# A four-layer graph network on one core: add the residual earlier on VectorE, move the idle matmuls, square product over 128 rows

## The edit

- New tables `START` and `TURN`, so a new order on every engine. On DVE the last residual of g-2 now follows `h_low` of g directly, ahead of the gate sums, the second residual and the statistics of g-1. `acc_start` of g (L1184) comes between `cell_zh` and `cell_end` of g-2. The adjacency copy, now a strand, comes after `qk`; the scaling of the normalized rows of g-1 follows the key rows. The gate sums of the input are a strand too, and keep their place after the second `h_low`. On PE the last low tap of g-2 comes right ahead of the transposes of h1 of g-1.
- The 16 idle matmuls ahead of value product i = 1, for each graph from 1 on, become 14 for graph 1 alone. From graph 2 on, eleven stand ahead of `qk`, which waits for `kq_rows`.
- The square product reads 128 rows of `cols` and of `F[s][:, 2, :]` in place of four.

```diff
-START = (0.000, 132.248, 264.495, 396.735, 528.996, 661.212, 793.461, 925.711, 1057.960,
+START = (0.000, 132.727, 265.452, 398.178, 530.912, 663.636, 796.364, 929.092, 1061.821,
...
+    ("DVE", "gate_rows"): (862.115,),
+    ("DVE", "adjacency"): (880.343,),
...
-                    if i == 1 and g >= 1:
-                        busy(B[s][:, 0, :], 16)
+                    if i == 1 and g == 1:
+                        busy(B[s][:, 0, :], 14)
...
             def keys(g):
                 s = g % SLOTS
                 yield
+                if g >= SLOTS:
+                    busy(B[s][:, 0, :], 11)
                 pe.wait_ge(*after("kq_rows", g))
...
-                pe.matmul(B[s][0:AUG, 2, :], cols[0:ROWS5 - 1, CI["nq0"]:CI["nq0"] + AUG], F[s][0:ROWS5 - 1, 2, :],
+                pe.matmul(B[s][0:AUG, 2, :], cols[:, CI["nq0"]:CI["nq0"] + AUG], F[s][:, 2, :],
                           start=False, stop=True, skip_group_check=True).then_inc(S["aug_banked"], 1)
...
+            def gate_rows(g):
+                s = g % SLOTS
+                yield
+                dve.wait_ge(*own("normed", g, 2 * TILES - 1))
+                dve.tensor_scalar(F[s][:, 5, :], hN[s][:, :], 0.0, 0.5, ALU.max, ALU.mult).then_inc(S["h_half"], 1)
+                dve.wait_ge(*after("h_half", g))
+                gate_dots(s, 5, 1, 0, "gate_h")
+
+            def adjacency(g):
+                s = g % SLOTS
+                yield
+                dve.wait_ge(loaded["adjN"][s], (g // SLOTS) * 32 + 32)
+                dve.wait_ge(*after("hp_banked", g))
+                dve.tensor_scalar(AN[s][:, :, :], adjN[s][:, :, :], 0.0, None, ALU.not_equal)\
+                    .then_inc(S["adjacency"], 1)
...
-            in_order("DVE", weights, values, softmax, denominators, tile_copies, layer1, layer2, layer3)
+            in_order("DVE", weights, values, softmax, denominators, tile_copies, layer1, gate_rows, adjacency, layer2, layer3)
```

More of the change, by code:

```diff
@@ L80 @@
        "h": 2, "y_banked": 2, "residual": 4}
-START = (0.000, 132.248, 264.495, 396.735, 528.996, 661.212, 793.461, 925.711, 1057.960,
-          1190.209, 1322.458, 1454.707, 1586.956, 1719.206, 1851.455, 1983.704)
+START = (0.000, 132.727, 265.452, 398.178, 530.912, 663.636, 796.364, 929.092, 1061.821,
+          1194.549, 1327.277, 1460.006, 1592.734, 1725.462, 1858.190, 1990.919)
 TURN = {
-    ("SP", "transfers"): (0.000, 48.998, 85.288, 121.171, 225.497, 259.895),
-    ("Pool", "inputs"): (241.306, 244.836, 342.396),
-    ("Pool", "normalized"): (304.344, 305.393, 311.739, 312.427, 313.053, 315.215, 315.215, 317.181, 317.799,
[25 rows of a table removed]
-    ("Activation", "values"): (459.851, 468.485, 473.420, 477.167, 502.920, 505.854),
-    ("Activation", "weights"): (462.075, 466.894, 470.238, 504.696, 506.504),
-    ("Activation", "softmax"): (484.640, 487.097, 487.713, 488.374, 500.048, 503.585, 503.614, 505.583, 505.583,
[5 rows of a table removed]
-    ("Activation", "tile_copies"): (510.264, 518.241, 525.900, 531.310, 534.459, 543.548, 544.734, 547.375, 555.640,
[9 rows of a table removed]
[L134 to L142, removed]
[9 rows of a table removed]
@@ new lines @@
+    ("SP", "transfers"): (0.000, 66.743, 88.459, 158.896, 245.382, 250.418),
+    ("Pool", "inputs"): (495.376, 496.259, 580.866),
+    ("Pool", "normalized"): (542.932, 544.699, 548.143, 551.519, 551.519, 551.760, 551.760, 554.985, 557.996,
[25 rows of a table added]
+    ("Activation", "values"): (778.646, 782.909, 784.881, 785.857, 809.244, 811.778),
+    ("Activation", "weights"): (779.129, 779.170, 793.784, 823.225, 826.224),
+    ("Activation", "softmax"): (794.633, 799.459, 799.459, 801.566, 803.816, 810.333, 810.333, 811.077, 811.077,
[5 rows of a table added]
@@ new lines @@
+    ("Activation", "tile_copies"): (815.060, 826.192, 831.465, 844.911, 853.171, 856.824, 857.391, 860.046, 868.517,
[9 rows of a table added]
+    ("DVE", "values"): (717.417, 726.985, 736.223, 740.238, 743.541, 744.222, 750.680, 751.004, 751.693, 753.582),
+    ("DVE", "weights"): (732.768, 740.237, 743.154, 743.154, 745.684, 751.209, 760.877, 779.766),
+    ("DVE", "softmax"): (747.751, 748.412, 748.412, 748.412, 751.418, 754.002, 754.002, 754.605, 755.976, 755.976,
+        759.898, 761.000, 768.257, 768.610, 770.732, 771.448, 786.477, 793.234, 794.938, 795.942, 797.851, 800.750,
+        800.849, 801.215, 806.126, 815.239, 815.721, 815.721, 841.244, 843.391, 848.336, 852.124),
@@ new lines @@
+    ("DVE", "denominators"): (751.250, 751.250, 751.250, 752.941, 755.143, 756.099, 758.430, 760.123, 765.406,
+        768.196, 768.258, 769.012, 780.045, 784.698, 787.714, 794.604, 800.725, 800.848, 802.313, 802.434, 819.776,
+        819.902, 828.191, 832.028, 834.507, 836.110, 839.640, 845.720, 853.314, 853.554, 856.645, 856.845),
+    ("DVE", "tile_copies"): (754.809, 758.359, 763.691, 767.878, 777.616, 789.998, 796.372, 801.216, 826.114,
+        830.923, 834.151, 837.691, 850.241, 856.402, 857.770, 857.997),
@@ L152 @@
+    ("DVE", "layer1"): (858.622, 859.810, 859.810, 859.811, 861.971, 862.170, 862.241, 862.366, 863.003, 863.653,
+        866.391, 868.003, 868.004, 868.004, 868.665, 868.837, 868.837, 874.798, 874.798, 874.798, 876.336),
+    ("DVE", "gate_rows"): (862.115,),
+    ("DVE", "adjacency"): (880.343,),
[5 rows of a table added]
 }
@@ L1266, in attention @@
                         .then_inc(S["att_dve"], 1)
-                def gate_dots(of, side, a, signal):
-                    for t in range(TILES):
-                        last = dve.tensor_tensor_reduce(out=F[s][:, 3, part(t)], in0=F[s][:, of, part(t)],
-                                                        in1=cols[:, CI["gw0"] + a:CI["gw0"] + a + DIM], scale=1.0, scalar=0.0,
-                                                        op0=ALU.mult, op1=ALU.add, accum_out=gate[s][:, side, t:t + 1])
-                    last.then_inc(S[signal], 1)
                 yield
@@ L1291, in layer1 @@
                 h_low(g, 1)
-                yield
-                dve.tensor_scalar(F[s][:, 5, :], hN[s][:, :], 0.0, 0.5, ALU.max, ALU.mult).then_inc(S["h_half"], 1)
-                dve.wait_ge(*after("h_half", g))
-                gate_dots(5, 1, 0, "gate_h")
                 yield
@@ L1316, in layer1 @@
                 dve.wait_ge(*after("hp", g))
-                gate_dots(2, 2, DIM, "gate_hp")
+                gate_dots(s, 2, 2, DIM, "gate_hp")
                 dve.wait_ge(*after("gate_h", g))
@@ L1332, in layer1, with gate_dots @@
                 yield
+                norm_scale(g, 2, X)
+            def gate_dots(s, of, side, a, signal):
+                for t in range(TILES):
+                    last = dve.tensor_tensor_reduce(out=F[s][:, 3, part(t)], in0=F[s][:, of, part(t)],
+                                                    in1=cols[:, CI["gw0"] + a:CI["gw0"] + a + DIM], scale=1.0, scalar=0.0,
+                                                    op0=ALU.mult, op1=ALU.add, accum_out=gate[s][:, side, t:t + 1])
+                last.then_inc(S[signal], 1)
+            def gate_rows(g):
[8 more added lines that the diff above has]
+                yield
                 dve.wait_ge(loaded["adjN"][s], (g // SLOTS) * 32 + 32)
@@ L1336, in layer1 @@
                     .then_inc(S["adjacency"], 1)
-                yield
-                norm_scale(g, 2, X)
             def cand_a(g, cell):
```

## The computation

```python
# 0: eight heads of masked attention, sigmoid of (projection + h)
attn = softmax(leaky_relu(q + k.T + (1 - adj) * -1e9)); out = sigmoid(attn @ feat @ fp_w + fp_b + h)
# 1: gated attention
att = softmax(where(adj > 0, e + e.T, -9e15), axis=1) * adj
hp = relu(att @ hW); c = sigmoid(concat([h, hp]) @ gate_w + gate_b); out = c * h + (1 - c) * hp
# 2: five rounds of message passing with a GRU cell
agg = (adj != 0).T @ (h @ weight[l]); h = gru(agg, h)
# 3: two convolutions (the second of 17 taps), a distance kernel, and a GRU cell
s = h @ w_se.T + b_se; dist = |s_i|^2 + |s_j|^2 - 2 s_i.s_j; A = exp(-dist)
x_in = concat([relu(conv2(relu(conv1(h))) + h), A @ relu(h @ w_msg.T + b_msg)]); out = gru(x_in, h)
```

## Where the time went without the edit

| | |
|---|---|
| timed runs | 2158.74, 2161.02 and 2164.31 us, median 2161.02 |
| profiled execution | 2156.58 us, of which the span from first to last instruction is 2154.8 |
| mean granted TensorE clock | 0.994 |
| busy share of the span | PE 96%, PEld 82%, DVE 75%, ACT 70%, POOL 36% |

### Its profile

The page is one execution under the profiler, slowest core; times in us unless marked ns, Lnnn a source line. Parts: engine busy times, 40 slices in busy tenths (PEclk is TensorE's granted clock), DMA queues, the critical chain, the costliest instruction groups (busy, mean ns, idle before and its releaser), DMA issues. The chain is left out here.

```text
span 2154.8 us, 34486 instructions
## 1 busy us (share of the span) xinstructions
PE 2077.1 (96%) x12526; PEld 1758.3 (82%) x12526; DVE 1617.7 (75%) x4801; ACT 1503.3 (70%) x2984; POOL 772.6 (36%) x888
## 2 busy tenths in 40 slices
PE   6899999999999999999999999999999999999987
PEld 6778797887978878797887978878797887979865
DVE  6687887868778677887868778687887868778653
ACT  6677594967849577594967849577694967859532
POOL 2433334243423424344243423434333343423411
PEclk9999999999999999999999999999999999999999
DMA  3101000010100101001010100101000010100100
GB/s 126 45 21 45 25 14 32 25 45 25 45 25 1 45 25 45 25 6 40 26 45 25 45 25 1 45 25 45 25 30 22 20 45 25 45 6 1 45 6 5
DMA packets 47306, 65.61 MB, mean 30 GB/s; under 512 B 3744, under 2 KB 21536, under 8 KB 47008
## 3 DMA queue, kind: packets, MB, share of 16 engines
q1 hardware_dynamic: 47136, 63.42, 8.9%
HBM read 59.22 MB, written 4.19 MB: 29 GB/s over the span
## 5 line engine op out<-in xcount | busy, mean ns | idle before, releaser
L642 PE MATMUL banks<-F,PT 128*128 128x128 f32 x4096 | 543.8, 276 | 3.1 <-ACT PT L936 2.4
L642 PEld LDWEIGHTS banks<-F,PT 128*128 128x128 f32 x4096 | 509.0, 192 | 18.8 <-DVE PT L1238 4.7
L443 POOL TENSOR_SCALAR U<-U,rden 128x512 f32<-128x512 f32 x192 | 132.5, 698 | 297.2 <-DVE rden L1230 297.2
L1238 DVE COPY PT<-banks 128x512 f32<-128x512 f32 x256 | 175.2, 684 | 77.6 <-PE banks L636 75.3
L971 ACT ACTIVATE F<-banks,dcols 128x512 f32<-128x512 f32 x288 | 195.7, 686 | 49.5 <-PE banks L510 45.6
L936 ACT ACTIVATE PT<-banks 128x512 f32<-128x512 f32 x256 | 151.2, 591 | 85.4 <-PE banks L636 85.4
L443 POOL TENSOR_SCALAR tiles<-tiles,rden 128x512 f32<-128x512 f32 x192 | 137.5, 727 | 134.8 <-DVE rden L1230 134.6
L476 POOL TENSOR_TENSOR HS<-HT,HS 128x512 fp32r<-128x512 f32 x64 | 83.5, 1304 | 240.1 <-ACT HS L1000 240.1
L443 POOL TENSOR_SCALAR adjT<-adjT,rden 128x512 f32<-128x512 f32 x128 | 88.6, 696 | 194.6 <-DVE rden L1230 194.5
L506 PE MATMUL banks<-HS,WH 128*128 128x512 f32 (+1 forms) x368 | 153.0, 416 | 1.5 <-ACT HS L899 1.4
L413 POOL TENSOR_TENSOR rstd<-var,mhalf 128x4 f32<-128x4 f32 x64 | 67.0, 1047 | 240.4 <-DVE var L1138 240.4
(11 more groups left out here) (221 smaller groups left out, 5352.0 us busy)
## 6 DMA issues: line engine op xcount, KB each, us to landing
adjN<-in_adj_dram SPq DMA_DIRECT2D x32, 1024.0 KB, 5.6
adjT<-in_adjt_dram SPq DMA_DIRECT2D x16, 1024.0 KB, 5.5
xin<-in_x_dram SPq DMA_DIRECT2D x18, 256.0 KB, 2.8
out_dram<-X SPq DMA_DIRECT2D x16, 256.0 KB, 5.9
F<-in_wraw_dram SPq DMA_DIRECT2D x1, 1076.0 KB, 9.7
adjT<-in_c2w_dram SPq DMA_DIRECT2D x1, 1024.0 KB, 11.7
PT<-in_fcw_dram SPq DMA_DIRECT2D x1, 512.0 KB, 5.7
PT<-in_fpw_dram SPq DMA_DIRECT2D x1, 512.0 KB, 7.1
```

The source lines that it names most:

```text
L443: pool.tensor_scalar(SC[s][h % RING][:, t, 0:NODES], SC[s][h % RING][:, t, 0:NODES], rden[s][:, h % RING, t:t + 1], 1.0, ALU.mult, ALU.mul ...
L642: last = pe.matmul(B[s][:, 3, part(j)], PT[s][:, k, part(j)], G[s][:, k, h * DIM:(h + 1) * DIM], start=(h == 0 and j == 0 and k == 0), sto ...
L1238: dve.tensor_copy(PT[s][:, j, :], pt_bank(s, j)).then_inc(S["pt_dve"], 1)
```

## Timing with the edit

The edit saved 0.91% of the run time.

The changed kernel takes 2141.29 us (median of four runs, 2138.16 to 2145.16) against 2162.61 for the kernel before beside it: ratio 0.9909, 95% interval 0.9887 to 0.9931. It is faster, and the time lies 2.7 us under the forecast of 2144. The profiled execution took 2139.23 us, 17.35 less than the one before.

The account below looks back on a forecast made before the run. PE, busy 96% of the span, was taken as the bound. Square product 5.9, waits around Y 8.4 and clock 2.6 make 16.9 off the profiled 2156.58: 2139.7, or 2144 with 4.4 carried over; range 2128 to 2162.

Parts of the forecast that it names:

- Square product: On PE, reading 128 rows instead of four saves 0.37 us a graph, 16 times, so 5.9 us.
- The rows rival: At the square product, the number of rows does not matter and nothing is saved: 2150 us; chance 0.07.
- The waits around Y: PE's waits around the transposes of Y: gain 1.37 less 0.8, so 0.6 us a graph over 14 graphs, 8.4 us.
- that rival: The gate sum on DVE stays slow beside POOL, so nothing is gained around Y: 2152 us; chance 0.13.
- the step to the key rows: On DVE after the transposes of Y: key rows end at +6.5, so PE idles 1.3 us before `qk`.
- the wait ahead of Y: PE waits 1.1 us before the transposes of Y instead of 0.28, from `acc_start` (0.5) and the late attention product (0.3).
- The adjacency copy: On DVE, moved behind `qk`, covered by the first cell's products: costed at nothing, up to 1.2 us a graph if uncovered.
- The disturbed graph: The one graph whose due times tie, so the residual still follows the statistics: its extra 3.6 us taken as staying.
- The clock: PE's granted clock falls to 0.50 once instead of three times, beside the graph with the late residual: 2.6 us saved.
- The rival in which the clock falls in most graphs: Ahead of `qk`, key rows come 1.1 us later, PE idles 2.4 us, 12 more falls: 2175 us; chance 0.13.
- The softmax: Rival: PE gets a new wait among the heads, one microsecond a graph: 2158 us, no change; chance 0.12.
- The 4.4 us carried over to the median: Profiled execution before was 4.4 us under the timed median of 2161.02; added to 2139.7 to give 2144.

Follow-up runs that it names:

- the last run: Kernel before with residual and adjacency copy moved, square product over 128 rows, two reads first, copies of the first two value products behind the L1387 read: 2132.69 us, ratio 0.9858.
- three sister kernels: Changed kernel with 64 rows in the square product (2149.25 us), with the tie broken (2137.65), and with that plus `acc_start` earlier (2138.64).

## Looking back

### Why the prediction was right, and where its terms were off

**Square product.** 0.37 us a graph was forecast; 0.37 was measured alone, and 0.37 graph by graph between 64 and 128 rows. The rule of the Trainium skill that was weighed against it ("TensorE: Matmul & The Clock Gate", section "LDWEIGHTS (loading the stationary operand)"), that a weight load's time does not depend on its rows, is borne out for the load: its records take about 160, 162 and 167 ns with 4, 64 and 128 rows. It does not follow that the step costs the same, since the loads of 4 and 64 rows, and those behind them, were no longer hidden. The rows rival is out.

**The waits around Y.** The places and sizes after Y came out as worked out: key rows done at +6.46 (6.5 forecast), 1.25 ahead of `qk` (1.3), first cell at +9.31 (9.3). The gate sum is not slow any more, so that rival is out. In the step to the key rows, the prediction's own terms add to about 6.2 and not to the 6.5 that it put; the residual was done at +1.38 where it had 1.2, which is most of the difference. What was off is the wait ahead of Y: 0.66 in place of 1.1. Of the 0.8 behind it, 0.3 was for the last attention product. It came 0.84 later relative to PE (to the transposes of the new h of g), as forecast, but took 1.01 in place of 1.34, since less of it lay beside POOL, so that the cell's first step (L1354) starts no later relative to PE than before. The other 0.5 was for `acc_start`, which cost about 0.4. So the gain per undisturbed graph around Y was 1.22 − 0.37 = 0.85 and not 0.6. The two ends read off PE give a little more, 1.36 − 0.38 = 0.98. The other 0.13 is not idle time, since PE idles about as long in the rest of the graph as before (0.36 and 0.33); it lies in distances between matmuls, and which of them is not settled.

**The adjacency copy** was costed at nothing, covered by the first products of the cell. That is right for the changed kernel, but the cover named was not what carried it: with that same cover the move alone costs 0.25 us a graph. The tables also put two copies and one masked score of g behind the cell's reads, which the prediction did not name. In the changed kernel both copies start at +14.19, behind the last of these reads at +13.59. In the kernel before, the same order made the move pay (128.0 to 127.1 in the last run); taking the copies back ahead in the changed kernel was not tried.

**The disturbed graph** was to stay at 3.6 over the others. It stayed, at 5.5: the wait was 4.43 us where 3.9 was forecast, and the idle matmuls come behind it, at half clock, and cost 2.4. Breaking the tie removed it.

**The clock.** One fall forecast; none in this execution outside the disturbed graph, but two to four in three sister kernels with the same 1.25 us wait. Over the profiled executions, graphs with a wait of 1.63 us there fell in 10 of 26 cases, with 1.25 to 1.3 in 8 of 54, and with 0.5 or less in none of 97. The rival in which the clock falls in most graphs was a real danger: without the idle matmuls, behind a wait of 3.76 us, it fell in all, and the time was 2167.97. The wait of 2.4 us that the rival names was not tried. The forecast's own price of a fall, 1.3, was right for the short kind.

**The softmax** rival is out: of PE's idle time of 2.28 us in the graph shown, 0.66 and 1.25 stand at the places above and 0.34 ahead of L733.

**Sum.** 16.9 us forecast against 17.35 in the profiled execution. Larger than forecast were the waits (13 × 0.25 = 3.3) and the falls (1.3). The disturbed graph gave 1.6 less (0.66 more time, where 0.97 less stood in the sum), and the ends 2.4 less: 1.65 longer, where the square product of the other two graphs had 0.74 in the sum. So errors of 4.6 us one way and 4.0 the other nearly cancel: the mechanisms were right, but that the total came within half a microsecond is luck. The 4.4 us carried over to the median measured 2.1 (2141.29 against 2139.23), and that is most of the 2.7 by which the time lies under 2144. The lower bound of the range, 2144 − 1.4 − 8.4 − 5, is 2129 and not 2128.

### What to carry to other kernels

Before moving a step on a busy engine, list what stands behind it up to the next reader of another engine; the same move lost 0.25 us a graph or won, by two copies that were not part of it. A step moved inside a stretch without idle time only moved the wait here. Idle matmuls cost nothing up to the length of the wait that they filled, and they kept the clock up; behind another wait they cost 2.4 us. A table of due times deserves a look at its near ties.

### What the hardware showed that was not expected

- The square product (two instructions) over 4 or 64 rows, among products of 128 rows, took 0.37 us more than over 128, the same for 4 and 64, through loads that did not overlap. Products of 101 rows (one instruction) among those of 128 took nothing more, and their loads did overlap.
- The clock falls came in two lengths, 3.41 us at about 1.35 us each and 6.83 us at about 2.3 (behind 3.76 us of idle time). Ahead of the first transposes of Y the time at 0.50 varies from 3.4 to 17.1 us over the traces, and these transposes start between 237.97 (with 3.4) and 243.19 (with 17.1). The changed kernel with 11 and with 16 idle matmuls, alike up to that place, start them at 239.65 and 243.00.
- Two DVE operations took longer beside a POOL one, by most of the overlap: the gate sum 0.28, 0.33, 0.64 or 1.38 us, the attention product 0.68, 1.01 or 1.33. Not every operation did: the residual, of which all 0.69 us lie beside `x_h_hp` in the changed kernel, took what it takes alone.
